# Splitting an expert's next weights before, not between, the reads of its output tiles

## The diff under test

In chunks 1, 2 and 3 of every expert but the last, VectorE used to split the weight pieces between the reads of the output tiles: with three pieces in four tiles one each after tiles 1, 2 and 3, with two pieces one each after tiles 1 and 3. Now it splits all of the chunk's pieces after `read_turned` and before the first `read_rows`. The instructions, their operands and their number are the same; only the order on VectorE differs, and nothing changes on the other engines.

```diff
                     if not (last and c == NC - 1):
                         read_turned(*following(n, par, c))
+                    if not last:
+                        for j in PIECES_IN.get(c, ()):
+                            split_weights(n + 1, 1 - par, j)
                     at_least(dve, y_out[parity(par, c)], before(n, par, c))
-                    pieces = () if last else PIECES_IN.get(c, ())
                     for i in range(z - a):
                         read_rows(n, par, c, i)
-                        for j in pieces[i * len(pieces) // (z - a):(i + 1) * len(pieces) // (z - a)]:
-                            split_weights(n + 1, 1 - par, j)
```

## The computation

```
h = gelu(einsum('ecd,edh->ech', buf, W1) + b1[:, None, :], approximate=False)
...
x = (16, 512, 256), B*S = 8192 tokens; E = 8, D = 256, H = 1024, capacity = round(2 * 8192 * 1.05 / 8)
```

## Where the time went without the edit

| | |
|---|---|
| time, median of 3 runs | 5943.05 us (5942.82 to 5947.24) |
| profiled execution, its own time | 5942.82 us |
| its span in the trace | 5941.1 us |
| TensorE busy, whole span | 4958.5 us (83%) |
| VectorE busy, whole span | 3704.7 us (62%) |
| expert loop, 5220 to 5320 us: TensorE, VectorE, ScalarE busy | 99.51, 76.16, 41.45 us of 100, clock 1.00 |
| one row tile on TensorE, start to start (5300.08 to 5302.91) | 2.83 us |

### One profiled run, no edit

The page is one execution under the profiler, slowest core; times in us unless marked ns, Lnnn a source line. Parts: engine busy times, 40 slices in busy tenths (PEclk is TensorE's granted clock), DMA queues, the critical chain, the costliest instruction groups (busy, mean ns, idle before and its releaser), DMA issues. The chain is left out here.

```text
span 5941.1 us, 92241 instructions
## 1 busy us (share of the span) xinstructions
PE 4958.5 (83%) x28271; PEld 2741.2 (46%) x28272; DVE 3704.7 (62%) x7456; ACT 2671.6 (45%) x3525; POOL 1021.1 (17%) x786
## 2 busy tenths in 40 slices
PE   5777997789768999999999999999995308999960
PEld 3444664544324444444444444444434306888850
DVE  4555674311255888888788878888853406777753
ACT  1223553111223777776676767776760003444420
POOL 3440001411241000000000000000003360000016
PEclk8888998899877999999999999999987658999985
DMA  6445665721365333333343334433316432122125
GB/s 220 118 120 149 166 164 148 229 72 28 107 192 97 68 69 66 56 54 63 68 70 65 57 63 70 68 70 56 43 19 192 146 128 88 58 67 70 60 70 182
DMA packets 361217, 578.54 MB, mean 97 GB/s; under 512 B 55424, under 2 KB 256575, under 8 KB 358640
## 3 DMA queue, kind: packets, MB, share of 16 engines
q1 hardware_dynamic: 342800, 522.40, 36.7%
q0 software_dynamic: 14768, 50.51, 2.4%
q10 hardware_dynamic: 3264, 0.79, 0.1%
HBM read 296.67 MB, written 197.24 MB: 83 GB/s over the span
## 5 line engine op out<-in xcount | busy, mean ns | idle before, releaser
L1180 DVE TENSOR_REDUCE full_peak<-full_item 128x1 f32<-128x512 f32 (+2 forms) x3392 | 2036.1, 655 | 467.3 <-PE full_item L1247 462.0
L1150 ACT ACTIVATE full_prob<-full_score 128x1024 f32<-128x1024 f32 (+1 forms) x1792 | 1650.0, 960 | 646.6 <-PE full_score L1258 640.0
L1247 PE MATMUL full_item<-full_kst,full_qst 49*128 49x512 f32 (+1 forms) x4096 | 1203.5, 406 | 44.8 <-DVE full_peak L1180 24.1
L1258 PE MATMUL full_score<-full_qst,full_kst 51*128 51x512 f32 (+1 forms) x3328 | 1110.2, 448 | 17.7 <-ACT full_prob L1150 12.0
L1258 PEld LDWEIGHTS full_score<-full_qst,full_kst 51*128 51x128 f32 (+1 forms) x3328 | 480.2, 183 | 931.3 <-ACT full_prob L1150 601.2
L1272 PE MATMUL full_value<-full_prob,full_vaug 128*17 128x512 f32 x6656 | 886.3, 605 | 0.8 <-ACT full_raw L1137 0.7
L1247 PEld LDWEIGHTS full_item<-full_kst,full_qst 49*128 49x128 f32 x4096 | 629.1, 189 | 189.1 <-DVE full_peak L1180 130.6
L2158 ACT ACTIVATE moe_h<-moe_hbank,moe_b 128x512 f32<-128x512 f32 (+1 forms) x320 | 199.5, 623 | 460.6 <-PE moe_hbank L2251 457.3
L2261 PE MATMUL moe_ybank<-moe_w_both,moe_h_high 128*128 128x512 f32 x1088 | 389.2, 400 | 0.0
L754 DVE TENSOR_REDUCE win_peak<-win_item 128x2 f32<-128x384 f32 x512 | 262.4, 553 | 126.1 <-PE win_item L794 119.1
L728 ACT ACTIVATE win_prob<-win_score 128x768 f32<-128x768 f32 x256 | 207.4, 811 | 275.5 <-PE win_score L808 272.3
(11 more groups left out here) (224 smaller groups left out, 6720.5 us busy)
## 6 DMA issues: line engine op xcount, KB each, us to landing
full_kst<-full_high SPq DMA_DIRECT2D x256, 200.1 KB
full_ctxT<-in_ctxT SPq DMA_DIRECT2D x16, 1601.0 KB
full_kst<-full_low SPq DMA_DIRECT2D x128, 200.1 KB
win_qst<-scratch_q SPq DMA_DIRECT2D x384, 64.0 KB
full_qst<-scratch_q SPq DMA_DIRECT2D x384, 64.0 KB
scratch_xbuf<-ctxp_zero POOLq DMA_DIRECT2D x17, 1024.0 KB
scratch_attn<-win_raw SPq DMA_DIRECT2D x64, 256.0 KB, 2.1
scratch_q<-open_parts SPq DMA_DIRECT2D x64, 256.0 KB, 3.5
```

The source lines that it names most:

```text
L1150: nc.scalar.activation(prob[h][(s.par * PAIRS + t) % 2][0:rows, 0:banks, :], score[u % 2][0:rows, 0:banks, :], ACT.Exp, scale=SCALE).then_ ...
L1180: nc.vector.tensor_reduce(peak[s.par][:, hq:hq + len(qts), c], src, AX, ALU.max).then_inc(item_read, 1)
L1247: ins = nc.tensor.matmul(ps[:, at:at + z - a], qst[s.slot][rows, h // 2, qt * P:(qt + 1) * P].bitcast(F32R), kst[s.slot][rows, h // 2, a:z ...
L1258: ins = nc.tensor.matmul(score[u % 2][0:z - a, kt % 2, :], kst[s.slot][rows, h // 2, a:z].bitcast(F32R), qst[s.slot][rows, h // 2, :].bitc ...
```

## Timing with the edit

Change in run time: +1.3%.

| | before | after |
|---|---|---|
| time, median | 5942.93 us | 6022.23 us (6014.62 to 6033.16, 4 runs) |
| ratio to before | | 1.0133, 95% interval 1.0115 to 1.0151 |
| profiled execution / its span | 5942.82 / 5941.1 us | 6021.98 / 6020.2 us |
| expert stage on TensorE, first hidden to last row matmul | 816.7 us (4931.24 to 5747.90) | 902.2 us (4926.13 to 5828.35) |

The change made the kernel slower by 1.3%. The expert stage grew by 85.6 us in the profiled executions. The stages ahead of it, whose code is the same, brought its first hidden matmul 5.1 us earlier in this one, and 1.3 us less came after it: 85.6 - 5.1 - 1.3 = 79.2 us between the two profiled executions.

A forecast was written before the change was run, and what follows sets the result against it. The prediction took TensorE to bound the expert stage. Stalls of 54 us (chunks 1 and 2) and 8 us (chunk 3) plus 13 us of clock loss made 75 us, so 6018 us, range 5996 to 6040.

The forecast's parts named there:

- The place and kind of the loss: Row phase of the expert loop: third row tile waits for VectorE's first read, one stall a chunk, TensorE without slack.
- The size of a stall: Third tile about 3.85 us late in chunks 1 and 2 (14 times, 54 us), 1.1 us in chunk 3 (8 us).
- The clock: After stalls in chunks 1 and 2 TensorE may drop to 1.2 GHz; half of the 14 counted, 13 us.
- The cost of one loss: TensorE at clock 0.50 for about 3.8 us after a wait, costing near 1.9 us of work.
- The sum: Expert loop: 54 us and 8 us of stalls plus 13 us of clock loss, 75 us, so 6018 us.
- The other side: Expert loop: VectorE's lead prevents stalls, its earlier start wins back some 5 us between experts: 5938 us; faster 0.01.

## Looking back

### Why the prediction was right, and where its sum was off

**The main cause.** Splitting three weight pieces before the first output tile is read makes VectorE 4.20 us late for that read, and TensorE, which has only two output banks, starts the third tile 3.65 us late. That happened 14 times, and 7 times it came 0.92 us late after two pieces: 57.6 us. At each of the 14 long waits the granted clock fell to 0.50, the 1.2 GHz level, and TensorE worked for some microseconds at it, which cost 27.4 us more (28.1 us with what the restarts after the short waits take). With four output banks instead of two and the same late reads the kernel took 5938.69 us against 5938.90 us for the kernel before: nothing else in the new order costs time that can be measured. With the wait kept but filled by 15 matmuls that nobody needs, it took 5999.11 us, with the clock at 1.00 throughout the expert stage, which was 26.7 us shorter than with the change: the waits alone are worth about 60 us, and the clock the rest.

**The place and kind of the loss: right.** The prediction had TensorE bounding the expert loop without slack, one stall a chunk before the third tile, 21 stalls in all, and nothing won back at the chunk's end. The trace has exactly these 21 waits, 54.2 us as the profile counts idle time and 57.6 us from matmul start to matmul start. The second number is the one that adds up to the time: the profile's idle time starts only when the last matmul's modelled end is reached, 0.28 us after its start, where the next one would have started after 0.12 us.

**The size of a stall: slightly too large.** 3.85 us was forecast for three pieces and 3.65 us measured, 1.1 us for chunk 3 and 0.92 us measured. The forecast took 1.47 us for a piece from a place where a piece is followed by another kind of work; three in a row take 1.40 us each. So the forecast had 62 us of waits, and 57.6 us were measured.

**The clock: the step that missed.** The prediction counted half of the 14 long waits as losing the clock, 13 us. All 14 lost it, at 1.4 to 2.8 us each, 27.4 us. The cost of one loss, "near 1.9 us", was right (mean 1.96 us). It rested on a single earlier place, where after 4.28 us of waiting TensorE ran at 0.50 for 3.8 us as the prediction read it, nearer 3.7 us by the rows (from 4655.98 on, a clock of 0.50 up to 4658 and of 0.59 in the 2 us behind). It doubted that a shorter wait after dense work would do the same every time; but even in a kernel with only two pieces ahead of the read, where the third tile was 2.25 us late, the clock was lost in 12 cases of 14. The Trainium skill, "TensorE: Matmul & The Clock Gate", section "HAM oscillation — how this bites in real kernels", describes a kernel in which every wait between bursts of matmuls makes the next burst start at the low rate. The trace agrees that each of the 14 long waits lost the clock, but only 7 of the third tiles started at the low level; at the other 7 the clock fell up to 1.45 us after the start. The same page of the Trainium skill, section "Loop structure matters more than you think", says of a loop whose next matmuls follow at once that VectorE's copy out of PSUM does not break the full clock. The kernel before is such a loop, and its clock is 1.00 in this stage. With the change the next matmuls do not follow at once: the same copy, made 4.20 us later, holds TensorE up, and the mean clock falls to 0.96.

**The sum: right, partly by luck.** The steps gave 75 us for the stage, where 85.6 us were measured: some 4 us too many for the waits and some 14 us too few for the clock, errors that partly cancel. The forecast of 6018 us still lies only 4 us below the measured 6022.23 us, because the profiled execution came to the first hidden matmul of the expert stage 5.1 us earlier than before and spent 1.3 us less after the stage, with the same code there. Nothing in the traces ties these 6.4 us to the change; what they come from is open.

**The other side.** The prediction's strongest way to no loss was that VectorE had enough lead. It had 0.61 us, from the end of the first read at 5302.30 to the third tile at 5302.91; even a single piece ahead of the read, 1.40 us, was too much: in the 14 chunks with three pieces it alone made the kernel slower by 13.3 us. The small waits between experts, near 6 us in all, stayed as they were (from matmul start to matmul start 5.9 us before, 6.1 us after): that VectorE now has its pieces behind it at a chunk's end gave nothing back.

### What to carry to other kernels

With two output banks a consumer that reads the first tile late stops the producer at the third; here the pieces of background work on the consumer's engine cost nothing between the reads, and even one of them cost time ahead of the first read, where the slack was 0.6 us. Compare the length of what is moved with that slack in the timeline, not with the engine's idle share: VectorE was a quarter idle here and the move still cost 79 us. When a bottleneck TensorE is made to wait for some microseconds, add the slow matmuls at the wait to the wait itself; here they were a third of the loss, and matmuls without a use in the gap brought that third back, while two more output banks brought all of it back.

### What the runs showed of the hardware

The clock can fall after the work has gone on. After one wait of 3.65 us, which ended at 5659.14, it was still 1.00, fell only during the next tile and came back at about 5664 (stretches of the changed kernel):

```profile
5658.00:5659.00 1.00, 0.00 (x0) 0.00 (x0) 0.97 (x3) 0.00 (x0) 0.00 (x0) 1.00 0.03 8
5659.00:5660.00 1.00, 0.86 (x5) 0.77 (x6) 0.85 (x3) 0.00 (x0) 0.00 (x0) 1.00 0.00 0
5660.00:5661.00 1.00, 1.00 (x6) 0.91 (x6) 0.00 (x0) 0.00 (x0) 0.00 (x0) 0.80 0.00 0
5661.00:5662.00 1.00, 1.00 (x5) 0.81 (x5) 0.00 (x0) 0.00 (x0) 0.00 (x0) 0.50 0.00 0
...
5664.00:5665.00 1.00, 1.00 (x7) 0.87 (x7) 0.38 (x1) 0.00 (x0) 0.00 (x0) 1.00 0.00 0
```

So it was at 7 of the 14 long waits, and at all 12 losses of the kernel with two pieces ahead: the clock fell only after the third tile had started, up to 1.54 us after.

In these traces all 14 delays of 3.65 us and 12 of 14 delays of 2.25 us lost the clock, and none of the 28 delays of 0.85 to 0.92 us did. Nor did any of the 14 delays of 3.65 us that were filled with matmuls. What a loss cost goes with when the clock fell. At five of the 14 long waits it fell 0.8 to 1.5 us before the third tile started, and these cost 2.4 to 2.8 us each; at the other nine it fell later, and they cost 1.4 to 1.6 us each, as did the 12 with two pieces ahead (1.6 us).

The timed runs of the change spread over 6014.62 to 6033.16 us, where the kernel before spread over 5942.4 to 5947.24 us beside them. That the spread comes from the varying cost of a loss is likely but was not tested.
